# Attention with causal masks: 64-row mask products, a different order in the attention stage, late expert biases

### What is the reference?

```python
def tok(x, W_h, b_h, W_o, b_o, W_r, b_r):            # x 16x4000 -> 16x250x256
    hid = silu(einsum('bnf,if->bni', x_cat, W_h) + b_h)
    return einsum('bni,hi->bnh', hid, W_o) + b_o + einsum('bnf,hf->bnh', x_cat, W_r) + b_r

def attn(x, W_dq, W_uq, W_dkv, W_uk, W_uv, W_o):      # x is layernorm(h)
    Q = ((x @ W_dq) @ W_uq).reshape(B, S, 16, 16)
    c_kv = x @ W_dkv
    K, V = (c_kv @ W_uk), (c_kv @ W_uv)               # same shape as Q
    scores = einsum('bqhd,bkhd->bhqk', Q, K) / 4
    attn = softmax(where(causal, scores, -inf))
    return einsum('bhqk,bkhd->bqhd', attn, V) @ W_o

def ffn(x, router_w, router_b, w1, b1, w2, b2):
    gates = top2(softmax(x @ router_w + router_b))
    for e in range(8):
        out += gates[e] * (gelu(x @ w1[e] + b1[e]) @ w2[e] + b2[e])

h = tok(x); h = h + attn(layernorm(h)); h = h + ffn(layernorm(h))
```

### What does the change do?

It has four parts. The mask product of 125 rows becomes four products of 64 rows, two for each bank, each with half the columns (126 are cut into 64 and 62, or 62 and 64, for each of two blocks); the factors are new tiles `unit` and `mask` that GpSimd makes in 64 partitions, and six DMAs of the setup block copy them to the other 64. On VectorE, the second half of the normalised output is made ahead of the splits of q and k, and the residual sum stands between these two splits. On TensorE and ScalarE, the second `scores_t` of a sequence's first step stands ahead of the compression and its rounding. The eight loads of the expert biases are issued behind the copies of ScalarE in the first block, and waited for at the end of the second.

```diff
--- before.py
+++ after.py
@@ -156,15 +156,13 @@
 
             @block.scalar
             def _(act):
-                with nc.allow_non_contiguous_dma(reason="biases, once"):
-                    for e in range(E):
-                        act.dma_start(b1s[:, e, :], b1[e, :].rearrange("(c p) -> p c", p=128)).then_inc(b1_in, 16)
-                act.wait_ge(b1_in, 16 * E)
-
                 for k in range(2):
                     act.wait_ge(won_ps, k + 1)
                     act.copy(wot[:, 2 * k:2 * k + 2, :].rearrange("p c n -> p (c n)"),
                              ps[:, 5 + k, :])
+                with nc.allow_non_contiguous_dma(reason="biases, once"):
+                    for e in range(E):
+                        act.dma_start(b1s[:, e, :], b1[e, :].rearrange("(c p) -> p c", p=128)).then_inc(b1_in, 16)
 
             @block.gpsimd
             def _(pool):
@@ -241,6 +239,7 @@
                     pair(e)
                 for u in range(2):
                     sp.wait_ge(h_stored[u], 16 * E)
+                sp.wait_ge(b1_in, 16 * E)
 
             @block.scalar
             def _(act):
@@ -339,8 +338,10 @@
 
         ccol = sb("ccol", [128, 4], F32)
         s_q, s_k, s_c, k_one = (ccol[:, j:j + 1] for j in range(4))
-        mask_q = sb("mask_q", [TT, 2, HALF], BF16)
-        mask_k = sb("mask_k", [TT, 2, HALF], BF16)
+        halves = {"q": (HALF // 2 + 1, 63), "k": (HALF // 2 - 1, 62)}
+        unit = {n: sb(f"unit_{n}", [128, 2, TT], BF16) for n in halves}
+        mask = {n: [sb(f"mask_{n}{c}", [128, 2, w], BF16) for c, w in enumerate((cut, HALF - cut))]
+                for n, (cut, _) in halves.items()}
         below = sb("below", [TT, TT], BF16)
         ones = sb("ones", [TT, 128], BF16)
         iota_e = sb("iota_e", [TT, 1, E], F32)
@@ -429,6 +430,7 @@
 
         up_in, proj_in, ccol_in = sem("up_in"), sem("proj_in"), sem("ccol_in")
         crow_ready, up_high = sem("crow_ready"), sem("up_high")
+        masks_made, masks_copied = sem("masks_made"), sem("masks_copied")
         ln_loaded, res_loaded, scattered = sem("ln_loaded"), sem("res_loaded"), sem("scattered")
 
         wraw = sb("wraw", [128, 2, D], F32)
@@ -468,7 +470,11 @@
                 sp.dma_start(rb[:, 0, :], router_b.rearrange("(o e) -> o e", o=1).broadcast_to([TT, E])
                              ).then_inc(proj_in, 16)
                 load_res(sp, 0)
+                sp.wait_ge(masks_made, 1)
+                for m in (*unit.values(), *mask["q"], *mask["k"]):
+                    sp.dma_start(m[LOW:128, :, :], m[0:LOW, :, :]).then_inc(masks_copied, 16)
                 sp.wait_ge(ccol_in, 64)
+                sp.wait_ge(masks_copied, 16 * 6)
 
             @block.scalar
             def _(act):
@@ -486,8 +492,9 @@
 
                 for w in (*wuh, *wul):
                     pool.memset(w[:, :, :, SPAREB, :].bitcast(F32), 0.0)
-                for m in (mask_q, mask_k, ones):
-                    pool.memset(m[:, :] if m is ones else m[:, :, :], 1.0 if m is ones else 0.0)
+                for m in (*unit.values(), *mask["q"], *mask["k"]):
+                    pool.memset(m[0:LOW, :, :], 0.0)
+                pool.memset(ones[:, :], 1.0)
                 pool.memset(below[:, :], 1.0)
                 pool.memset(mxt[:, :], 0.0)
                 pool.memset(v[:, :, :, :], 0.0)
@@ -499,12 +506,24 @@
                 pool.iota(reg_i[:, :], pattern=[[REGION, E]], base=0, channel_multiplier=0)
                 pool.drain()
 
-                pool.affine_select(out=mask_q[:, :, :], in_=mask_q[:, :, :], compare_op=ALU.is_ge, fill=NEG, base=0,
-                                   pattern=[[1, 2], [-1, HALF]], channel_multiplier=1)
-
-                pool.affine_select(out=mask_k[:, :, :], in_=mask_k[:, :, :], compare_op=ALU.is_ge, fill=NEG, base=0,
-                                   pattern=[[-1, 2], [1, HALF]], channel_multiplier=-1)
-
+                for n, (_, rows_) in halves.items():
+                    for c, (lo, hi) in enumerate(((0, rows_), (rows_, TT))):
+                        pool.affine_select(out=unit[n][0:LOW, c, lo:hi], in_=unit[n][0:LOW, c, lo:hi],
+                                           compare_op=ALU.not_equal, fill=1.0, base=-1, pattern=[[-1, hi - lo]],
+                                           channel_multiplier=1)
+                for c in range(2):
+                    pool.affine_select(out=mask["q"][c][0:LOW, :, :], in_=mask["q"][c][0:LOW, :, :],
+                                       compare_op=ALU.is_ge, fill=NEG, base=-1 - c,
+                                       pattern=[[1, 2], [-1, mask["q"][c].shape[2]]], channel_multiplier=1)
+                    pool.affine_select(out=mask["k"][c][0:LOW, :, :], in_=mask["k"][c][0:LOW, :, :],
+                                       compare_op=ALU.is_ge, fill=NEG, base=1,
+                                       pattern=[[-1, 2], [1, mask["k"][c].shape[2]]], channel_multiplier=-1)
+                pool.drain()
+                pool.memset(unit["q"][0:1, 1, 0:halves["q"][1]], 1.0)
+                pool.memset(unit["k"][0:1, 0, halves["k"][1]:TT], 1.0)
+                pool.memset(mask["k"][0][0:1, :, :], NEG)
+                pool.drain()
+                pool.nop().then_inc(masks_made, 1)
                 pool.affine_select(out=below[:, :], in_=below[:, :], compare_op=ALU.is_gt, fill=0.0, base=0,
                                    pattern=[[1, TT]], channel_multiplier=-1)
                 pool.memset(v[:, :, :, DK:DK + 1], 1.0)
@@ -747,9 +766,9 @@
                             copy_turned(turn_n_ps, b - 1, ont, on_turned)
                         if not (last and d == 3):
                             augment(n + 1, (d + 1) % NG)
+                        exps(n, d, 1)
                         if d == 0 and not last:
                             round_c(b + 1)
-                        exps(n, d, 1)
                         if d == 2 and back2:
                             exp_logits(b - 2)
                         if d == 3 and not last:
@@ -832,13 +851,19 @@
                     dve.tensor_tensor(w_part(b, d, 1), wraw[:, :, :], w_part(b, d, 0),
                                       ALU.subtract).then_inc(w_low, 1)
 
-                def split_qk(m, g):
+                def split_q(m, g):
                     dve.wait_ge(q_round, m + 1)
                     split(qs[:, g, :, :].rearrange("p a n -> p (a n)"), q_r[:, :, :].rearrange("p a n -> p (a n)"),
                           s_q, ps[:, BQ, 0:2 * S], q_split)
+
+                def split_k(m, g):
                     dve.wait_ge(k_round, m + 1)
                     split(ks[:, g, :, :].rearrange("p a n -> p (a n)"), k_r[:, :, :].rearrange("p a n -> p (a n)"),
                           s_k, ps[:, BK, 0:2 * S], k_split)
+
+                def split_qk(m, g):
+                    split_q(m, g)
+                    split_k(m, g)
 
                 def split_c(b):
                     dve.wait_ge(c_round, b + 1)
@@ -990,15 +1015,17 @@
                             logits(b - 2)
                         if more:
                             maxima(n + 2, 0)
+                        if d == 2 and back1:
+                            norm_o(b - 1, 1)
+                        if not (last and d > 0):
+                            if back1 or d > 0:
+
+                                dve.wait_ge(st_ps, 2 * n)
+                            split_q(n + 3, (d + 3) % NG)
                         if d == 3 and back1:
                             add_res(b - 1, not back2)
                         if not (last and d > 0):
-                            if back1 or d > 0:
-
-                                dve.wait_ge(st_ps, 2 * n)
-                            split_qk(n + 3, (d + 3) % NG)
-                        if d == 2 and back1:
-                            norm_o(b - 1, 1)
+                            split_k(n + 3, (d + 3) % NG)
                         if d == 3 and back2:
                             if more:
 
@@ -1118,12 +1145,15 @@
                                            start=False, stop=True)
                         mm.then_inc(done, 1)
 
-                def masked(bank, mask, lower, upper):
-
-                    for a in range(2):
-                        both = ps[0:TT, bank + a, 0:2 * S].rearrange("p (k n) -> p k n", k=2)[:, :, 0:HALF]
-                        pe.matmul(both, identb[0:TT, 0:TT], mask[:, :, :], start=True, stop=False,
-                                  skip_group_check=True)
+                def masked(bank, name, lower, upper):
+
+                    cut = halves[name][0]
+                    for c, (lo, hi) in enumerate(((0, cut), (cut, HALF))):
+                        for a in range(2):
+                            rr = slice(a * LOW, (a + 1) * LOW)
+                            both = ps[0:TT, bank + a, 0:2 * S].rearrange("p (k n) -> p k n", k=2)[:, :, lo:hi]
+                            pe.matmul(both, unit[name][rr, c, :], mask[name][c][rr, :, :], start=c == 0, stop=False,
```

(9 more changed lines are left out.)

### Where does the old version spend its time?

The page is one execution under the profiler, slowest core; times in us unless marked ns, Lnnn a source line. Parts: engine busy times, 40 slices in busy tenths (PEclk is TensorE's granted clock), DMA queues, the critical chain, the costliest instruction groups (busy, mean ns, idle before and its releaser), DMA issues. The chain is left out here.

```text
span 1115.7 us, 27660 instructions
## 1 busy us (share of the span) xinstructions
PE 1007.6 (90%) x8774; PEld 830.4 (74%) x8775; DVE 675.0 (61%) x1802; ACT 538.9 (48%) x1057; POOL 256.5 (23%) x286
## 2 busy tenths in 40 slices
PE   3992699999999999999998889999999999999990
PEld 3882466777777777777776768998989898998980
DVE  3113367788888888888886535555555555555550
ACT  1221367777877777777776313333323233333320
POOL 0002000022221112222222411332323233332322
PEclk9997599999999999999997889999999999999996
DMA  4122111132322222222222251323323232323326
GB/s 42 56 62 77 33 30 51 53 87 86 85 76 70 70 79 85 79 72 80 73 84 76 82 176 29 58 42 55 54 43 58 39 58 39 58 45 52 53 26 166
DMA packets 79169, 73.63 MB, mean 66 GB/s; under 512 B 26780, under 2 KB 70614, under 8 KB 78934
## 3 DMA queue, kind: packets, MB, share of 16 engines
q1 hardware_dynamic: 50806, 52.91, 17.3%
q0 software_dynamic: 19424, 19.01, 10.1%
q10 hardware_dynamic: 8896, 1.15, 0.7%
HBM read 43.08 MB, written 33.98 MB: 69 GB/s over the span
## 5 line engine op out<-in xcount | busy, mean ns | idle before, releaser
L1452 ACT ACTIVATE hg<-ps,b1s 128x256 f32<-128x256 f32 x312 | 122.2, 474 | 277.7 <-PE ps L1594 277.7
L1594 PE MATMUL ps<-xs,ws 128*128 128x256 bf16 x1872 | 212.1, 274 | 0.3 <-issue 0.3
L1609 PE MATMUL ps<-ws,hs 128*128 x1872 | 210.6, 273 | 0.0
L1594 PEld LDWEIGHTS ps<-xs,ws 128*128 x1872 | 183.8, 98 | 22.5 <-issue 0.6
L1609 PEld LDWEIGHTS ps<-ws,hs 128*128 128x128 bf16 x1872 | 183.1, 98 | 20.9
L1555 POOL DMA_INDIRECT acc<-yt,target x78 | 127.6, 1636 | 48.6 <-issue 48.6
L783 POOL TENSOR_TENSOR rstd<-var_e,minus_half 125x2 f32<-125x2 f32 x33 | 27.4, 830 | 397.1 <-DVE var_e L887 397.0
L642 ACT ACTIVATE p<-ps 125x752 f32<-125x752 f32 x128 | 101.8, 795 | 32.2 <-PE ps L1130 30.7
L1496 DVE CAST hs<-hg 128x1024 bf16<-128x1024 f32 x78 | 54.2, 695 | 82.7 <-ACT hg L1452 82.7
L1498 DVE TENSOR_TENSOR hs<-hg,hs 128x1024 bf16<-128x1024 f32 x78 | 95.6, 1226 | 2.7
L658 ACT ACTIVATE qs<-ps 2x500 fp32r<-2x500 f32 x128 | 74.0, 578 | 37.7 <-PE ps L1162 36.3
(11 more groups left out here) (208 smaller groups left out, 1617.2 us busy)
## 6 DMA issues: line engine op xcount, KB each, us to landing
wraw<-in_L_ffn_w SPq DMA_DIRECT2D x128, 128.0 KB
tile_in<-rows SPq DMA_DIRECT2D x39, 272.0 KB, 3.1
h_ln<-acc SPq DMA_DIRECT2D x17, 250.0 KB
acc<-hout SPq DMA_DIRECT2D x16, 250.0 KB
h_new<-acc SPq DMA_DIRECT2D x16, 250.0 KB
acc<-h_new SPq DMA_DIRECT2D x16, 250.0 KB
out<-acc SPq DMA_DIRECT2D x1, 4000.0 KB, 14.9
rows<-p SPq DMA_DIRECT2D x5, 272.0 KB
```

The costliest lines, as they stand in the source:

```text
L1452: ins = act.activation(hg[u][:, j, :], hidden(j), ACT.Gelu, bias=b1s[:, bass.ds(e, 1), j])
L1594: mm = pe.matmul(hidden(j), w, xs[u][:, c, xp, :], start=n == 0, stop=n == 3 * DC - 1)
L1609: mm = pe.matmul(ps[:, BY + u, t * D:(t + 1) * D], hs[u][:, j, hp, t * 128:(t + 1) * 128], w, start=j == 0 and hp == 0 and wp == 0, stop=j ...
```

### What were the times without the change?

| quantity | before |
|---|---|
| time, median of 3 (lowest to highest) | 1116.57 us (1114.82 to 1117.61) |
| the profiled execution's own time, its span | 1117.55 us, 1115.7 us |
| TensorE matmul, busy | 1007.6 us, 90% of the span |
| TensorE weight load, busy | 830.4 us, 74% |
| VectorE, busy | 675.0 us, 61% |
| ScalarE, busy | 538.9 us, 48% |
| GpSimd, busy | 256.5 us, 23% |
| mean granted TensorE clock | 0.956 of full speed |
| 190 to 550 us, attention: TensorE, VectorE, ScalarE busy | 343.74, 295.26, 274.60 of 360 us, granted clock 1.00 |
| one sequence of attention, from one `compress` to the next | 30.4 us |
| 105 to 160 us, start of attention: TensorE busy | 36.89 of 55 us, granted clock 0.67 |
| queue of the transfers issued by SyncE in the expert stage, issue to landing | 3.1 us |

### What happened to the run time?

The kernel now needs 1.6% less time.

The changed kernel takes 1097.87 us, the median of 4 runs (1095.72 to 1101.58), beside 1117.09 us of the kernel before (4 runs). The ratio is 0.9841, with a 95% interval of 0.9817 to 0.9865: 17.8 us less by the ratio, 15 to 20 by its ends. The profiled execution took 1095.72 us, its span is 1093.8 us.

The account below looks back on a forecast made before the run. The prediction took attention as bound by TensorE's order of work (busy 343.74 of 360 us) and summed 1116.6 - 24 - 10 + 5 - 2 = 1085.6 us, stated as 1088 because VectorE may return some; it gave no range.

Parts of the forecast that it names:

- 0.1 us off each of 256 calls, 24 us in all: Attention's mask products on TensorE: four small ones take about 0.23 us, saving 1.6 us a sequence, about 24 us in all.
- Six copies add about 5 us: End of the setup block: six issues and a landing of up to 3.1 us add about 5 us ahead of attention.
- Half of the waits, 10 us: TensorE's attention waits for normalised output and exponentials, 1.4 us a sequence: half counted, 0.7 us each, 10 us in all.
- Scores ahead of compression: TensorE's order in attention: covers part of the wait for the exponentials, 8.4 us in 390 us.
- 2 us gained: Kernel start: bias loads behind the copies let the input land earlier, but their issue stands before the barrier; about 2 us.
- The strongest rival: Attention's masks: 64-row products don't overlap, cost 20 us more in 256 calls, waits only move; 1141 us, no chance given.

### Why the forecast had the direction, and its largest term did not hold

The forecast was 1088 us, 28.6 less than before; the kernel takes 1097.87 us instead of 1117.09, 17.8 us less by the ratio. The direction held and under two thirds of the gain came, but the main cause is another than the forecast's largest term. That the sum came this near is in part luck: the masks, counted at 24 us, brought 6 to 9, and the moved output, counted at less than 10, brought 14.

**The main cause: one piece of VectorE's work, moved.** Before, VectorE made the second half of the normalised output behind two splits of 0.73 us each, and TensorE, which takes its pieces in a fixed order, waited for it 0.9 us in every sequence (10.4 us between 160 and 550 us, 12 times). With this piece alone moved ahead of the splits the kernel takes 1101.09 us, a ratio of 0.9871 (0.9847 to 0.9894), 14.4 of the 17.8 us that the whole change gains. The converse holds too: the whole change with VectorE's two moves undone takes 1116.27 us, a ratio of 0.9997, no gain at all. The move of the residual sum was not run by itself; the change without its masks (0.9865) is no faster than the one moved piece (0.9871), so with the old masks no effect of the residual sum, the compression and the biases together is seen. With the new masks the two moves of VectorE are worth about 17 us together by the ratios (0.9997 to 0.9841). The 3 us more than with the one piece are within the intervals, so a share of the residual sum isn't shown.

**"0.1 us off each of 256 calls, 24 us in all" was the step that failed.** The mechanism held: the 64-row products of the two row halves overlap. Four of them, 504 columns, are followed by the scores after 0.13 us, where one projection product of 250 columns is followed by the next after 0.12 us. With the kernel before and the new masks alone, TensorE's busy time between 190 and 550 us fell from 343.74 to 320.79 us; for a sequence that is 26.6 instead of 29.0 us, more than the 1.6 us less that were counted. What failed is the step from TensorE's work to the time. The stretch was called bound by TensorE since it was 95% busy, so its saving was taken as time. With the masks alone its waits rose from 18.8 to 42.0 us in 390, a sequence became only 0.53 us shorter (29.84 instead of 30.37), and attention 8 to 9 us by the traces. Most of the work saved came back as waits for the exponentials (8.4 to 17.3 us) and for the normalised output (10.4 to 15.3 us), operands that TensorE already waited for. The same masks bring 9 us of attention on top of the new order too (445.7 to 436.4 us), where waits for the maxima (7.5 us), the split compressed operand (7.4 us) and the turned rows (3.8 us) take the place of that for the normalised output, with VectorE busy 86%.

The Trainium skill, in "TensorEngine Tiling (Array Packing)", Key Properties, says that changing the tiling mode drains TensorE. The trace agrees in part: before, the weight loads stood still for 0.17 us between the 125-row masks and the 64-row scores; after, this halt is gone there and one of 0.16 us stands ahead of the masks where they follow the turn of the maxima. Behind the products of p and v, which have 125 rows too, the loads of the masks begin after 0.21 us in both kernels, so there the new change of rows shows no price of its own. So two neighbouring calls of the mask and score products lose the halts inside, and for a call by itself behind the turn the halt only moves.

**"Six copies add about 5 us" was right in kind and too small.** They add 7.1 us between the start of the setup block and the first statistics of attention (18.46 instead of 11.32): 3.7 us of issue and 3.5 us from the last issue to the next block. That is nearly what the masks save in attention, so that the masks alone, with their copies, change nothing: 1115.59 us beside 1115.61, ratio 1.0006 (0.9990 to 1.0022). With one copy instead of six, issued behind ScalarE's work, the same masks give 0.9943 (0.9920 to 0.9966), and the setup block is 11.6 us long instead of 17.9. The whole change with one copy was not run.

**"Half of the waits, 10 us" was too small, and it was put on both waits.** The wait for the normalised output went whole and carried the gain. Scores ahead of compression, which was to cover part of the wait for the exponentials, brought nothing: put back behind compression, the kernel takes 1094.9 us (0.9816, 0.9792 to 0.9839), beside 0.9841 (0.9817 to 0.9865). The later compression makes TensorE wait 7.4 us for the split operand; without it 8.5 us more stand in the wait for the exponentials (13.7 instead of 5.2).

**"2 us gained" by the late biases isn't shown.** The input lands at 8.0 instead of 11.0 us, and the first hidden product starts between 20.5 and 20.8 us in the four kernels with late biases and between 21.9 and 22.6 us in the four with early ones; but the setup block starts between 94.7 and 97.1 us in the kernels with early biases and between 95.2 and 96.2 us with late ones. What was won at the start, 1 to 2 us, is within what the embedding stage varies by from run to run. The late biases were not run alone.

Together, by the traces: about 12 us from the moved output and 9 us from the masks in attention, 7 us back in the setup block, and 4 us less between the last compression and the experts' first product (93.6 us instead of 97.8); with one output piece moved alone 3 us of these appear too. The mean granted clock of this stretch was 0.88 before, 0.91 in the changed kernel and 0.90 with the one piece moved, so the lower clock cost at most 11.7, 8.4 and 9.5 us there: an estimate from these means by which most of the 4 and the 3 us can be the clock.

The strongest rival that the prediction named was 64-row products that don't overlap, with waits that only change their place, at 1141 us. Its first half was wrong, as the products overlap. Its second half was right in the main for the masks alone. Its price was also added up wrong: four products at 0.1 us are 0.04 us more than the 0.36 us before, not 0.08, which gives 10 us for 256 calls and about 1132 us.

### What carries over to other kernels?

An engine that is 95% busy in a stretch need not be its limit while it regularly waits for the same operand: look at who ends its waits, and put that operand's maker first in its own queue before making the busy engine's work shorter. Where the trace shows such waits, don't count a saving of work at its full size; here 2.4 us less work for a sequence made it 0.53 us shorter, while one piece made earlier took 0.96 us off it. Count the setup that a new constant needs, issue by issue: six small copies ahead of a barrier cost about as much as the masks saved in the whole stage, and one packed copy in the shadow of other loads cost nothing that can be seen.

### What did the runs show of the hardware?

The granted clock was at full speed from 145 to 585 us in the kernel before, and in the two kernels with the old masks and the moved output. In every kernel with the 64-row masks it fell below that in some stretches of attention. Windows of 10 us in the changed kernel (window, length, busy us of PE, PEld, DVE, ACT and POOL, granted clock, DMA share, GB/s):

```profile
160.00:170.00 10.00, 8.92 (x97) 6.65 (x96) 7.15 (x15) 7.68 (x14) 1.15 (x2) 0.85 0.14 44
...
180.00:190.00 10.00, 8.53 (x88) 6.80 (x92) 8.34 (x24) 6.75 (x11) 1.26 (x2) 0.84 0.19 55
...
470.00:480.00 10.00, 9.81 (x93) 7.77 (x91) 8.65 (x33) 6.63 (x12) 2.71 (x4) 0.83 0.32 95
...
530.00:540.00 10.00, 9.82 (x93) 7.54 (x92) 7.94 (x34) 6.58 (x13) 1.17 (x3) 0.83 0.19 55
```

A mean of 0.83 over 10 us is a stretch at the lower of the two levels, 1.2 GHz, and the rest at 2.4 GHz. These four windows lack 0.65 of one window's clock, so by this estimate they cost at most 6.5 us; that is a part of what the masks saved in work and did not give in time. The early ones fall where attention fills up, and there every kernel with the new masks lacks about as much (3.3 to 4.1 us between 150 and 190 us). Between 190 and 580 us the fall does not go with the waits: the kernel with the masks alone and one copy waited 41.8 us between 160 and 550 and kept the full clock there, while the changed kernel waited 26.0 us and lost 3.5. So in the eight kernels traced the fall comes with the new masks, and whether it is by the waits or by the shorter products isn't shown. The Trainium skill, in "TensorE: Matmul & The Clock Gate", What's actually happening, says that the gate is opened by activity and closes without it, and knows only these two levels. The trace agrees in so far as the clock fell between 150 and 580 us in the kernels in which TensorE waited 26 us or more, and not in those in which it waited under 19.
